# A six-layer graph network on one core: spill rows loaded by column, and the last layer's normalization split over ACT and DVE

**Profiler page.** One profiled execution on the slowest core, in us unless ns is written; L12 is line 12 of the kernel. 1 busy time (PEld: TensorE's weight loads), 2 busy tenths in 40 slices (PEclk: granted clock), 3 DMA queues, 4 the chain that ended last, 5 costly groups with the idle time before them and its releaser, 6 DMA issues.

```text
span 3578.6 us, 92476 instructions
## 1 busy us (share of the span) xinstructions
PE 2981.0 (83%) x18530; PEld 2302.7 (64%) x18579; DVE 3064.9 (86%) x12770; ACT 2632.8 (74%) x8576; POOL 2369.1 (66%) x2580
## 2 busy tenths in 40 slices
PE   6927748888859999999998699996888688868886
PEld 2315538777746656656664599995777577757776
DVE  9999979999957888888888588885888588869999
ACT  7915538888837888888888588876999698964443
POOL 4000028998856767767775577767888688868886
PEclk9959979999979999999999799998999899989999
DMA  8000038887832332333331589887999799979997
GB/s 311 0 0 1 0 98 236 230 236 235 236 94 85 102 103 93 103 102 94 103 102 57 172 283 283 282 264 233 330 329 330 246 329 327 328 248 318 314 315 254
DMA packets 384707, 698.66 MB, mean 195 GB/s; under 512 B 64129, under 2 KB 69327, under 8 KB 384575
## 3 DMA queue, kind: packets, MB, share of 16 engines
q1 hardware_dynamic: 339454, 618.75, 52.2%
q0 software_dynamic: 45120, 78.47, 8.6%
HBM read 464.97 MB, written 232.01 MB: 195 GB/s over the span
## 4 chain that ended last, share of the span: by engine, by line
PE 48%; DVE 25%; issue 12%; DMA 5%; POOL 5%; ACT 2%; DVEq 2%; SPq 1%; ACTq 0%; POOLq 0%
PE bank L955 7%; PE bank L958 7%; DVE arena L1629 5%; DVE bn L1565 4%; DVE arena L1605 4%; PE bank L988 4%; PE bank L860 3%; DMA arena<-spill 3%; POOL rows_in L767 3%; PE bank L986 2%; PE bank L1043 2%; PE bank L1014 2%; PE bank L1017 2%; PE bank L1015 2%; PE bank L1023 2%
## 5 line engine op out<-in xcount | busy, mean ns | idle before, releaser
L955 PE MATMUL bank<-ident,arena 128*128 128x128 f32 x4704 | 632.8, 278 | 257.1 <-ACT arena L1146 96.0
L955 PEld LDWEIGHTS bank<-ident,arena 128*128 128x128 f32 x4704 | 519.9, 142 | 330.5 <-issue 219.4
L801 POOL TENSOR_TENSOR rs<-ve,powers 128x4 f32<-128x4 f32 x490 | 536.9, 1096 | 282.4 <-DVE ve L1577 275.9
L767 POOL DMA_INDIRECT rows_in<-y,idx_now x588 | 582.3, 990 | 150.5 <-issue 139.2
L958 PE MATMUL bank<-hot,rows_in 128*128 128x256 f32 x2352 | 610.5, 382 | 0.0
L1146 ACT ACTIVATE arena<-arena,own_c 128x128 f32<-128x128 f32 x1176 | 376.4, 395 | 225.5 <-DMA arena<-spill 223.4
L767 POOL DMA_INDIRECT rows_in<-x,idx_now x392 | 389.2, 993 | 113.1 <-issue 111.1
L988 PE MATMUL bank<-straight,arena 128*128 128x128 f32 x3136 | 461.5, 275 | 0.0
L988 PEld LDWEIGHTS bank<-straight,arena 128*128 128x128 f32 x3136 | 427.8, 192 | 41.9
L958 PEld LDWEIGHTS bank<-hot,rows_in 128*128 128x128 f32 x2352 | 404.8, 192 | 31.1
L1565 DVE BATCH_NORM_STATS2 bn<-arena 128x6 f32<-128x128 f32 x1960 | 422.8, 277 | 0.4
(11 more groups left out here) (320 smaller groups left out, 7369.1 us busy)
## 6 DMA issues: line engine op xcount, KB each, us to landing
arena<-spill SPq DMA_DIRECT2D x588, 256.0 KB
arena<-x SPq DMA_DIRECT2D x388, 256.0 KB
x<-arena SPq DMA_DIRECT2D x291, 256.0 KB
y<-arena SPq DMA_DIRECT2D x291, 256.0 KB
arena<-y SPq DMA_DIRECT2D x194, 256.0 KB
arena<-inv_rows SPq DMA_DIRECT2D x98, 256.0 KB, 4.8
spill<-zeros SPq DMA_DIRECT2D x1, 24960.0 KB, 67.3
arena<-in_x_dram SPq DMA_DIRECT2D x97, 256.0 KB
```

The costliest lines, as they stand in the source:

```text
L767: pool.indirect_dma_start(rows_in[:, k.slot, h, :], None, SOURCE[ph], bass.IndirectOffsetOnAxis(ap=idx_now[:, 0, k.slot, h:h + 1], axis=0) ...
L801: pool.tensor_tensor(out_[:, k.slot, :], in_[:, k.slot, :], powers[:, i, :], ALU.pow).then_inc(stage[gives], 1)
L955: nc.tensor.matmul(sub(into, a), sub(t, a), ident[:, :], start=t is rest and a == 0, stop=False, is_transpose=True, skip_group_check=True)
```

**Starting point.**

- median of three runs: 3583.69 us
- profiled execution, its own time: 3580.38 us
- its span: 3578.6 us
- PE, DVE, ACT, POOL busy in the span: 83%, 86%, 74%, 66%
- packets of the hardware queue: 618.75 MB, 52.2% of 16 engines' span
- packets of the software queue (GpSimd's): 78.47 MB, 8.6%
- loads of `spill`: 588, of 256 KB
- gathers of the overflow pass: 6, one in each of the six layers
- the overflow pass of each layer ends, near: 508, 1035, 2000, 2440, 2817, 3196 us

**Task.**

```python
def _layernorm(x, axis=-1, eps=1e-05):
    m = jnp.mean(x, axis=axis, keepdims=True)
    v = jnp.var(x, axis=axis, keepdims=True)
    return (x - m) / jnp.sqrt(v + eps)

def _gcn_conv(x, src, dst, deg_isqrt, W, b, n):
    h = x @ W
    norm = deg_isqrt[src] * deg_isqrt[dst]
    msgs = h[src] * norm[:, None]
    out = jax.ops.segment_sum(msgs, dst, num_segments=n)
    return out + b
...
    x = _layernorm(x + _L3_gnn_ref(x, edge_index, ...), axis=-1)
```

**Modification.** Each `spill` load becomes a loop over node columns: its trip count, `parts`, is read from a register and is 4 if any bucket overflowed, otherwise 1; a second loop of `makes_up` trips adds the semaphore counts of the loads that were left out. The three `spill` tiles in SBUF are zeroed once. In CV3, ACT takes the square root of the variance plus epsilon and DVE its reciprocal, in place of an addition on DVE and a power on POOL, and ACT applies the normalization to two of a block's four node columns.

```diff
-LOADS = {L0: 2, L1: 2, L2: 2, CV1: 2, CV2: 3, CV3: 3}
+SPILL_LOADS = A + A - 1
+LOADS = {ph: SPILL_LOADS + (2 if ph in (CV2, CV3) else 1) for ph in range(PHASES)}
...
             def load_spill(ph, k):
                 after(sp, "turned", ph, k.back(S))
                 alone(sp)
-                sp.dma_start(sm[:, k.s3, :], spill[bass.ds(k.b * BLK, BLK), :].rearrange("(p a) d -> p (a d)", a=A)
-                             ).then_inc(loaded[k.slot], 16)
+                sums_of = spill[bass.ds(k.b * BLK, BLK), :].rearrange("(p a) d -> p (a d)", a=A)
+                with sp.Fori(0, parts) as part:
+                    sp.dma_start(sm[:, k.s3, bass.ds(part * D, D)], sums_of[:, bass.ds(part * D, D)]
+                                 ).then_inc(loaded[k.slot], 16)
+                with sp.Fori(0, makes_up) as part:
+                    sp.sem_inc(loaded[k.slot], 16 * (A - 1))
...
             def store_result(ph, k):
                 after(sp, "result", ph, k)
                 alone(sp)
+                if ph == CV3:
+                    after(sp, "result_half", ph, k)
+                    alone(sp)
...
+            sp.wait_ge(s_over_n, 1)
+            parts = sp.value_load(trips[0:1, 4:5], min_val=1, max_val=A)
+            makes_up = sp.value_load(trips[0:1, 5:6], min_val=1, max_val=2)
+            sp.wait_ge(s_sm_zero, 1)
...
+            pool.memset(sm[:, :, :], 0.0).then_inc(s_sm_zero, 1)
...
-                    if ph in NORMED and j.exists():
+                    if ph in NORMED and ph != CV3 and j.exists():
                         power(ph, j, rs, ve, 0, "var_eps", "rstd")
...
+            def deviation(k):
+                after(act, "aggr", CV3, k)
+                after(act, "rstd", CV3, k.back(R))
+                nc.scalar.activation(ve[:, k.slot, :], mv[:, k.slot, :, 1], ACT.Sqrt, bias=eps_p[:, 0:1]
+                                     ).then_inc(stage["deviation"], 1)
+
+            def finish_half(k):
+                after(act, "shifted", CV3, k)
+                after_stores(act, CV3, k.back(R))
+                for a in range(HALF):
+                    last = nc.scalar.activation(sub(result_of(CV3, k), a), sub(res_of(CV3, k), a), ACT.Identity,
+                                                bias=nb[:, k.slot, a:a + 1], scale=rs[:, k.slot, a:a + 1])
+                last.then_inc(stage["result_half"], 1)
...
                     if k.exists():
                         own_scale(ph, k)
-
+                    if ph == CV3 and k.back(FINAL[ph]).exists():
+                        finish_half(k.back(FINAL[ph]))
+                    if ph == CV3 and k.back(FINAL[ph] - 1).exists():
+                        deviation(k.back(FINAL[ph] - 1))
...
+            V.tensor_scalar(parts_f[:, 0:1], trips_f[:, 3:4], float(A - 1), 1.0, ALU.mult, ALU.add)
+            link(V.tensor_scalar(parts_f[:, 1:2], trips_f[:, 3:4], -1.0, 2.0, ALU.mult, ALU.add))
+            link(V.tensor_copy(trips[:, 4:6], parts_f[:, :]))
...
-                for a in range(A):
+                for a in range(HALF if ph == CV3 else 0, A):
                     if ph in NORMED:
                         last = V.tensor_scalar(sub(result_of(ph, k), a), sub(res_of(ph, k), a), rs[:, k.slot, a:a + 1],
...
+                    if j.exists() and ph == CV3:
+                        after(dve, "deviation", ph, j)
+                        V.reciprocal(rs[:, j.slot, :], ve[:, j.slot, :]).then_inc(stage["rstd"], 1)
                     if j.exists():
                         after(dve, "rstd", ph, j)
                         shift(ph, j, mv, rs, nb)
-                    if late.exists():
+                    if late.exists() and ph != CV3:
                         variance_eps(ph, late, mv, ve)
```

More of the change, by code:

```diff
@@ L56 @@
     "slot_scale": (L1,),
+    "deviation": (CV3,),
+    "result_half": (CV3,),
     "hot": tuple(range(6)),
@@ L69 @@
     "aggr": (L0, L1, L2, CV3),
-    "var_eps": (L0, L1, L2, CV3),
+    "var_eps": (L0, L1, L2),
     "rstd": (L0, L1, L2, CV3),
@@ L177, in build @@
         trash_p = sb("trash_p", [P, 1])
+        eps_p = sb("eps_p", [P, 1])
         less_mark = sb("less_mark", [P, 1])
@@ L222, in build @@
         trips = sb("trips", [1, 6], I32)
+        parts_f = sb("parts_f", [1, 2])
         trips_f = sb("trips_f", [1, 6])
@@ L343, in build @@
          s_rank_in, s_ranked, s_put, s_counted, s_flags, s_flags_turned, s_over_n, s_nodes, s_sqrt, s_lists, s_ready,
-         s_biases, s_own_keys, s_mean_mm, s_deg_parts, s_deg_turned, s_deg_out, s_deg_stored, s_deg_ones, s_msg_bias, s_mean, s_gate_mm, s_gate_c, s_pass_done, s_idx_now, s_scales_stored, s_inv_turned, s_inv_out, s_inv_stored, s_alone) = (sem(n) for n in (
+         s_biases, s_own_keys, s_mean_mm, s_deg_parts, s_deg_turned, s_deg_out, s_deg_stored, s_deg_ones, s_msg_bias, s_mean, s_gate_mm, s_gate_c, s_pass_done, s_idx_now, s_scales_stored, s_inv_turned, s_inv_out, s_inv_stored, s_sm_zero, s_alone) = (sem(n) for n in (
              "edges_loaded", "weights_loaded", "zero_tile", "spill_zeroed", "constants", "dve_step", "pool_step",
@@ L349, in build @@
              "square_roots", "lists_ready", "scales_ready", "biases", "own_keys", "mean_product", "degree_parts", "degrees_turned", "degrees_out", "degrees_stored", "degree_ones", "message_bias", "mean_column", "gate_product",
-             "gate_constants", "pass_done", "indices_staged", "scales_stored", "inverses_turned", "inverses_out", "inverses_stored", "wait_alone"))
+             "gate_constants", "pass_done", "indices_staged", "scales_stored", "inverses_turned", "inverses_out", "inverses_stored", "sums_zero", "wait_alone"))
         over_staged, over_parts, over_step, over_turned, over_matched, over_scaled, over_ready, over_looked, over_summed, over_out = (
@@ L633, in _ @@
             pool.memset(less_mark[:, :], -MARK)
+            pool.memset(eps_p[:, :], LN_EPS)
             numbers(lane_h[:, :], [[1, P]])
@@ L1189, in step @@
                         own_scale(ph, k)
+                    if ph == CV3 and k.back(FINAL[ph]).exists():
+                        finish_half(k.back(FINAL[ph]))
+                    if ph == CV3 and k.back(FINAL[ph] - 1).exists():
+                        deviation(k.back(FINAL[ph] - 1))
+                if ph == CV3:
+                    nc.scalar.preload_act_table(ACT.Sqrt)
                 if ph in (CV1, CV2):
```

**Forecast.** VectorE was taken to bound CV3 and L0, TensorE GRU and L2, GpSimd's gathers to limit CV1 and CV2. Gains of 44 (CV3), 6 each (CV1, CV2) and 2 (L0) make 58 us, less 4 for loops: 3530 us, between 3502 and 3572.

**Effect.** The kernel now needs 0.7% less time.

The changed kernel takes 3559.24 us, the median of three runs (3557.13 to 3559.50), against 3583.69 us before. The ratio is 0.993 with a 95% interval of 0.9907 to 0.9952: faster by 24 us, where 54 us were forecast. The measured time lies in the range given, in its upper half; the gain is less than half of what was said.

A forecast was written before the change was run, and what follows sets the result against it.

The forecast's parts named there:

- VectorE's relief in CV3: Last layer CV3: VectorE loses half the finish, 53 us; blocks go from 3.71 to about 3.25 us, 44 us less.
- ScalarE takes the work and stays below: CV3: ScalarE, busy 179 us, takes in some 90 us more and stays below the other engines.
- DMA in CV3: CV3: block traffic falls from 1152 to 960 KB, DMA from 0.94 of 3.71 us to about 2.9 us.
- The two layers before, CV1 and CV2, 6 us each, and L0, 2 us: CV1 and CV2 lose short stalls on spill, 6 us each; L0 gives 2 us.
- their floor: CV1: GpSimd busy 296 us plus 41 between gathers, 337 us; CV1 and CV2 hardly under 3.5 us a block.
- I take off 4 for the register loops on the queue of SyncE: SyncE's queue: the register loops take 4 us off the summed gain of 58 us.
- the right rival: SyncE: loops of 1.5 us or over make 3.9 us, convolutions lengthen 0.2 us a block, some 3640 us; slower: 0.07.

**Why the forecast of 3530 us was right in direction and too large in size.**

**The measured outcome and its main cause.** The kernel became 24 us faster (3583.7 to 3559.2 us) because the split of the normalization in the last layer, CV3, took VectorE off that layer's limit: with the split alone and the old loads the kernel took 3536.5 us. It did not become 59 us faster because the two register loops of each spill load put about 1.0 us of instructions a block on SyncE, the engine that issues the loads and stores, and the added wait before the store 0.15 us more. That brought SyncE's work from 2.3 to some 3.6 us a block and made it set the pace of CV3: with both loops taken out the kernel took 3524.5 us, and with only the second made straight (the one that adds the missing semaphore counts) 3527.8 us.

**VectorE's relief in CV3: right.** The forecast took half of the finish (the last scaling of a block), 53 us, from VectorE, let the dropped addition of epsilon and the new reciprocal cancel, and came to 3.25 us a block and 44 us less. Without the loops CV3 lost 49 us (382.4 to 333.4), and VectorE was busy 289 of 305 us for about 94 blocks: 3.25 us a block. In the changed kernel VectorE's half of the finish took 56.4 us instead of 105.2.

**ScalarE takes the work and stays below: right.** It was to take some 90 us. Its half of the finish and the square root measured 81.3 and 26.8 us, in part overlapping its other instructions, so its busy time in CV3 rose by 81 us, from 179 of 360 to 260 of 350 us. One finish instruction takes 479 ns on ScalarE, 343 ns on VectorE. VectorE waited 21.9 us in CV3 for the square root; with the loops gone it did not wait for it at all, so that wait was slack left by SyncE's pace.

**DMA in CV3: misread, harmless in the sum.** The forecast took a DMA share of 0.94 for 3.5 us of transfers in a block of 3.71. With the split and the whole loads the same layer moved 355 GB/s instead of 313 and fell to 338.3 us, 3.3 us a block. A share of 0.94 still had room for 13% more bytes per second. Cutting 17% of a block's bytes was worth 5 us in CV3.

**The two layers before, CV1 and CV2, 6 us each, and L0, 2 us: too much and about right.** They gave 2.4, 1.5 and 2.4 us, and without loops 2.3, 2.1 and 3.3, so the loops are not what held CV1 and CV2. The forecast named GpSimd with the gaps between its gathers as their floor. In CV2 without loops GpSimd was busy 290 of 345 us and ScalarE 315; which of them holds these layers was not tested.

**The step that failed: "I take off 4 for the register loops on the queue of SyncE".** The 4 us have no working behind them, and the term measured 35 us (3559.2 us with both loops, 3524.5 without; 33 us if each is set against the kernel before as it was measured beside it). The forecast had the right rival in hand: it counted 2.4 us of issue work a block (measured 2.3) and said that loops of 1.5 us or over would bring SyncE to 3.9 us and lengthen the convolutions, some 3640 us in all. The loops measured 1.0 us, 0.4 and 0.6, so that case did not come, but they did their harm below its bound. The forecast compared SyncE's work with the old block of 3.7 us and not with the new one of 3.25 us: at 2.4 + 0.85 us it already sets the pace of a faster CV3, and the loops and the added wait made it some 3.6. With the old VectorE work in place the same loops did cost nothing in CV3 (383.5 against 382.4 us), which is why the danger can't be seen by trying the two halves of the change one at a time. The loop that only adds to a semaphore runs two trips, 0.6 us of short instructions, and straightening it gave back 31 of the 35 us.

Without the 4 us for the loops the forecast's gain was 58 us, and the kernel without loops gained 59. That agreement is in part luck: CV3 gave 5 us more than forecast, and CV1 and CV2 together 8 us less.

The Trainium skill, in "Advanced Engine Details and Errata", Control Flow Timing, puts an unconditional branch at about 51 ns and a compare-and-branch at about 108 ns. By the spacing of starts in the trace of the changed kernel, the compare-and-branch takes 74 to 85 ns where it falls through and 172 to 182 ns where it is taken, so the measured price lies on either side of that figure. The profile records only 34 to 50 ns of it, and the instruction stream must be priced by spacing. The Trainium skill, in "DMA: Bandwidth & Descriptors", Issuing engines are not separate DMA queues, says that spreading issues over engines saves only the issuing sequencer's time, "which is usually small relative to the DMA itself". Here one issue of 0.5 to 0.7 us is indeed small beside a spill load that lands 3.6 us after it. But the transfers overlap each other and the issues of one queue do not: four issues with their loops and waits came to 3.6 us of a block of 3.69 us.

**What to carry to other kernels.**

When a change relieves the limiting engine and adds work elsewhere, add the new work to each queue, that of the issuing engine too, and compare it with the new period, not with the old. The busy columns leave the issuing queue out: read its total wait in the stretch, and take it for full when that wait nears zero. In this kernel a register loop of one or two trips on the issuing engine cost 0.4 to 0.6 us a block, so keep the rare case out of the per-block stream or make the counts constant.

**What the runs showed of the hardware.**

- SyncE needs 0.5 to 0.7 us for a wait, the address and the issue of one transfer (0.33 to 0.36 us recorded as the issue itself). The spill load costs it 0.58 us from the issue before to its own, with 256 KB in the kernel before and with 64 KB in the kernel without loops.
- A loop of two trips with one semaphore addition takes 0.6 us; the loop around one transfer adds about 0.4 us (0.86 against 0.58 us from load to load, and 0.15 us for the end of the loop).
- The DMA share is not proportional to the bytes: 0.94 at 313 GB/s, 1.01 at 355 GB/s, both in CV3 with the same transfers; with a quarter of the spill bytes in 512-byte pieces (the changed kernel, and the one without loops) it was 0.86 at 267 and 0.94 at 299 GB/s.
